# A fused hybrid layer on one core: attention heads laid out in four bands of rows, so that two 64-row products stand side by side

### What is the reference?

```
qkv = x @ Wqkv                          # x: layer norm of the residual
logits = einsum('bihd,bjhd->bhij', q, k) / sqrt(8)
logits = logits + SLOPES[:, None, None] * (j - i), masked to j <= i
attn = softmax(logits)
out = einsum('bhij,bjhd->bihd', attn, v) @ Wout
x = x + out
# then: top 2 of 8 experts for each row of layernorm(x)
```

### What does the change do?

Heads are laid out in four bands of 32 rows (SPAN), one head a band, and two slots: slot s of the query matrix holds the heads with g % 2 = s. A product for the scores or the maxima takes one half of the rows (PAIR, 64 rows, two bands), and the two halves write different banks (5 and 6, or 2 and 3). The scores' last bank, 7, is written by both halves, with a wait on the first in between. The maxima of a quarter come in two passes over banks 2 and 3 in place of three passes over alternating banks: first the later 128 queries (two banks of 512 columns), then the earlier ones (256 columns in each bank); VectorE reduces both banks in one instruction a pass, with other work put between the passes. The second pass waits for the reduction of the first. The weighting of quarter G is issued after the scores of quarter G+1, the output steps move a quarter later, and the output projection goes to the next body, so the pipeline has one body more. The split of the queries and keys goes from quarter 0 to quarter 1 on VectorE, and the store after it with it. Routing of a group is done one sequence later, and the third group of rows is sent in the shared stage, ahead of the fourth.

```diff
@@ -52,6 +52,7 @@
 GRP = 8
 NGRP = NT // GRP
 ROUTED_IN_ATTENTION = NGRP - 1
+SENT_IN_ATTENTION = ROUTED_IN_ATTENTION - 1
 STRIDE = NT * P + TS
 SPARE = SLOTS - 2 * NT * P // TS
...
@@ -990,8 +991,9 @@
 
     def dispatch_first(pool, g, tiles=range(GRP)):
 
-        done = g - part.first
-        pool.wait_ge(placed, done + 1)
+        done = g - part.sent_first
+        if g >= part.first:
+            pool.wait_ge(placed, g - part.first + 1)
...
@@ -1138,8 +1140,9 @@
                 s = slice(tiles[0], tiles[-1] + 1)
                 nc.gpsimd.tensor_tensor(m.rstd[:, s], m.vareps[:, s], t.MHALF[:, s], ALU.pow).then_inc(rstd, 1)
             route.clear(pool)
-            for g in groups:
-                pool.wait_ge(rows_set, g - first + 1)
+            for g in range(SENT_IN_ATTENTION, NGRP):
+                if g >= first:
+                    pool.wait_ge(rows_set, g - first + 1)
...
@@ -1693,12 +1696,12 @@
         OT = [carve(F32, HG, SEQ) for _ in range(2)]
         ATT = carve(F32, TPB, D)
         ATH, ATL = carve(F16, SEQ), carve(F16, SEQ)
-        MX = carve(F32, 2, TPB, GH, 2)
-        M16 = carve(F16, 2, TPB, GH, 2, 2)
-        MROW = [carve(F16, SEQ) for _ in range(2)]
+        MX = carve(F32, 2, TPB, 2, GH)
+        M16 = carve(F16, 2, TPB, 2, GH, 2)
+        MROW = [carve(F16, 2, SEQ) for _ in range(2)]
         RC = carve(F32, TPB, NH)
         at[0] = max(at[0], routed.words)
-        QPAD = [carve(F16, HG, GH, SEQ) for _ in range(3)]
...
@@ -1727,16 +1734,16 @@
         batches = batch_norm_program(nc, t, sem, route, 0)
         row_stats, turned_batch = sem("row_stats"), sem("turned_batch")
 
-        STAGES = {b: (0 <= b < NB, -1 <= b < NB - 1, b < NB - 2, 1 <= b) for b in range(-2, NB + 1)}
+        STAGES = {b: (0 <= b < NB, -1 <= b < NB - 1, b < NB - 2, 1 <= b <= NB, 2 <= b) for b in range(-2, NB + 2)}
 
...
         def gate_group(b):
 
-            return (b - 5) // 4 if b >= 5 and (b - 5) % 4 == 0 and (b - 5) // 4 < ROUTED_IN_ATTENTION else None
+            return (b - 6) // 4 if b >= 6 and (b - 6) % 4 == 0 and (b - 6) // 4 < ROUTED_IN_ATTENTION else None
 
...
@@ -1753,27 +1760,27 @@
             def load_qk(c):
 
                 sp.wait_ge(dense_out[c % 2], 48 * (c // 2 + 1))
-                after(sp, st_mm, 4 * (c - 2))
+                after(sp, st_mm, 8 * (c - 2))
                 q, k = (t.dram["spread"][c % 3][i] for i in range(2))
-                sp.dma_start(KST[c % 3].bitcast(F32), k.rearrange("c d g G n -> (c d g) G n")).then_inc(qk_in[c % 3], 16)
+                sp.dma_start(KST[c % 3].bitcast(F32).rearrange("p G n -> p (G n)"),
+                             k.rearrange("c d g G n -> g (c d) (G n)")).then_inc(qk_in[c % 3], 16)
                 q = q.rearrange("c d g G n -> g (c d) G n")
                 for g in range(GH):
-                    sp.dma_start(QPAD[c % 3][g:P:GH, :, g, :].bitcast(F32), q[g]).then_inc(qk_in[c % 3], 16)
+                    sp.dma_start(QPAD[c % 3][SPAN * g:SPAN * g + SPAN, g % 2, :, :].bitcast(F32), q[g]).then_inc(qk_in[c % 3], 16)
 
             def spread_m(c, r, h):
                 after(sp, mrow_set, 2 * c + h + 1)
                 for g in range(GH):
-                    row = GH * 26 + g
-                    sp.dma_start(QPAD[c % 3][row:row + GH + 1:GH, 2 * h:2 * h + 2, g, :],
-                                 MROW[h][4 * g:4 * g + 4, :]).then_inc(mrow_in[h], 16)
+                    row = SPAN * g + MAX_ROW
+                    sp.dma_start(QPAD[c % 3][row:row + 2, g % 2, 2 * h:2 * h + 2, :],
+                                 MROW[h][2 * g:2 * g + 2]).then_inc(mrow_in[h], 16)
 
...
@@ -1806,11 +1813,11 @@
             for c in range(NB - 1):
                 pool.wait_ge(row_stats, c + 1)
                 batches.gpsimd(pool, c)
-                if c >= 5 and (c - 5) % 4 == 0:
-                    route.dispatch_first(pool, (c - 5) // 4)
-                if c >= 6 and (c - 6) % 4 == 0:
-                    route.dispatch_second(pool, (c - 6) // 4)
-            route.sent_all(pool, ROUTED_IN_ATTENTION)
+                if c >= 6 and (c - 6) % 4 == 0 and (c - 6) // 4 < SENT_IN_ATTENTION:
+                    route.dispatch_first(pool, (c - 6) // 4)
+                if c >= 7 and (c - 7) % 4 == 0 and (c - 7) // 4 < SENT_IN_ATTENTION:
+                    route.dispatch_second(pool, (c - 7) // 4)
...
-            def maxima(c, r, G, blocks):
-                if G == 0 and 0 in blocks:
+            def maxima(c, G, tile):
+
+                first = 1 - tile
+                if G == 0 and first == 0:
                     after(pe, qk_in[c % 3], 80 * (c // 3 + 1))
-                for k in blocks:
-                    n = 3 * G + k
-                    bank = ps[2 + n % 2]
-                    after(pe, m_red, 12 * c + n - 1)
-                    if k == 0:
-                        pe.matmul(bank, IDB, MASKB.rearrange("p g n -> p (g n)"), start=True, stop=False)
-                        for g in range(GH):
-                            ins = pe.matmul(bank[:, P * g:P * g + P], QPAD[c % 3][:, G, g, 0:P], KST[c % 3][:, G, 0:P],
-                                            start=False, stop=(g == GH - 1))
-                    else:
-                        out = bank.rearrange("p (h t n) -> p h t n", t=TPB, n=P)
-                        pe.matmul(out[:, :, 1, :], IDB, MASKB[:, 0:2, :], start=True, stop=False, skip_group_check=True)
-                        for h in range(2):
-                            g = 2 * (k - 1) + h
-                            for tile in range(TPB):
-                                ins = pe.matmul(out[:, h, tile, :], QPAD[c % 3][:, G, g, P:2 * P],
-                                                KST[c % 3][:, G, P * tile:P * tile + P], start=False,
-                                                stop=(h == 1 and tile == 1), skip_group_check=True)
-                    ins.then_inc(m_mm, 1)
+                after(pe, m_red, 8 * c + 2 * G + first)
+                keys, queries = P * tile + P, slice(P * tile, P * tile + P)
+                for a in range(2):
+                    out = ps[2 + a][:, 0:2 * keys].rearrange("p (s n) -> p s n", n=keys)[:, :, P * tile:P * tile + P]
+                    pe.matmul(out, IDB, MASKB[:, 0:2, :], start=True, stop=False, skip_group_check=True)
+                for s in range(2):
+                    for a in range(2):
+                        ins = pe.matmul(ps[2 + a][:, keys * s:keys * s + keys], QPAD[c % 3][PAIR[a], s, G, queries],
+                                        KST[c % 3][PAIR[a], G, 0:keys], start=False, stop=(s == 1), skip_group_check=True)
+                ins.then_inc(m_mm, 1)
 
...
@@ -1871,10 +1872,20 @@
                 for a in range(2):
                     out = ps[5 + a].rearrange("p (h t n) -> p h t n", t=TPB, n=P)
                     pe.matmul(out[:, :, 0, :], IDB, MASKT[:, 0:2, :], start=True, stop=False, skip_group_check=True)
-                    pe.matmul(ps[5 + a], KST[b % 3][:, G, 0:P], QPAD[b % 3][:, G, 2 * a:2 * a + 2, :], start=False, stop=True,
-                              skip_group_check=True)
-                pe.matmul(ps[7], IDB, MASKT.rearrange("p g n -> p (g n)"), start=True, stop=False)
-                pe.matmul(ps[7], KST[b % 3][:, G, P:2 * P], QPAD[b % 3][:, G, :, P:2 * P], start=False, stop=True).then_inc(st_mm, 1)
+                pe.matmul(ps[7], IDB, MASKT.rearrange("p g n -> p (g n)"), start=True, stop=False, skip_group_check=True)
+
+                def early(a):
+                    return pe.matmul(ps[5 + a], KST[b % 3][PAIR[a], G, 0:P], QPAD[b % 3][PAIR[a], :, G, :], start=False,
+                                     stop=True, skip_group_check=True)
+
+                def late(a):
+                    return pe.matmul(ps[7][:, SEQ * a:SEQ * a + SEQ], KST[b % 3][PAIR[a], G, P:2 * P],
+                                     QPAD[b % 3][PAIR[a], :, G, P:2 * P], start=False, stop=True, skip_group_check=True)
+                late(1).then_inc(st_mm, 1)
+                early(0)
+                early(1)
+                pe.wait_ge(st_mm, 8 * b + 2 * G + 1)
+                late(0).then_inc(st_mm, 1)
 
...
@@ -1882,7 +1893,7 @@
                 if G == 0:
                     after(pe, vset, b + 1)
                 if G % 2 == 0:
-                    after(pe, ot_set, 2 * b - 1 + G // 2)
+                    after(pe, ot_set, 2 * b + G // 2)
                 half = ps[4][:, SEQ * (G % 2):SEQ * (G % 2) + SEQ]
                 for g in range(GH):
...
@@ -1929,51 +1940,52 @@
                             route.logits_taken(pe, gate_group(b - 1))
                         if rank_group(b - 1) is not None:
                             route.ranks_taken(pe, rank_group(b - 1))
-                        after(pe, mrow_set, 2 * b + 1)
+                        after(pe, vset, b + 1)
                         turn_maxima(b, 1)
                     if G == 2 and first:
+                        after(pe, mrow_set, 2 * b + 2)
```

(193 more changed lines are left out.)

13 lines of the change are left out of this document (5 added, 8 removed).

### Where does the old version spend its time?

The page is one execution under the profiler, slowest core; times in us unless marked ns, Lnnn a source line. Parts: engine busy times, 40 slices in busy tenths (PEclk is TensorE's granted clock), DMA queues, the critical chain, the costliest instruction groups (busy, mean ns, idle before and its releaser), DMA issues. The chain is left out here.

```text
span 1053.4 us, 21196 instructions
## 1 busy us (share of the span) xinstructions
PE 712.2 (68%) x7378; PEld 509.0 (48%) x7378; DVE 642.8 (61%) x1459; ACT 445.2 (42%) x873; POOL 481.3 (46%) x569
## 2 busy tenths in 40 slices
PE   0469747721888981468998867866852787988860
PEld 0254325420776871245556544544530566867650
DVE  6989976612665763865666645744721865755655
ACT  5542475510544442554555434433541333443433
POOL 2136768874476764100212342244153362755660
PEclk9969978865998996679999988988985998988885
DMA  9300013324333233212222221222101303333407
GB/s 291 85 14 1 0 41 81 74 59 45 61 77 73 64 60 137 86 38 57 57 67 57 70 60 44 60 62 61 48 26 30 55 29 67 67 72 64 75 23 239
DMA packets 137507, 70.45 MB, mean 67 GB/s; under 512 B 89237, under 2 KB 126619, under 8 KB 137400
## 3 DMA queue, kind: packets, MB, share of 16 engines
q1 hardware_dynamic: 113646, 44.16, 18.9%
q0 software_dynamic: 9088, 16.88, 5.5%
q10 hardware_dynamic: 14672, 8.06, 2.8%
HBM read 26.61 MB, written 30.50 MB: 54 GB/s over the span
## 5 line engine op out<-in xcount | busy, mean ns | idle before, releaser
L2106 DVE TENSOR_REDUCE ARENA<-banks 128x2 f32<-128x512 f32 (+1 forms) x192 | 126.7, 687 | 119.2 <-PE banks L1844 81.7
L1429 ACT ACTIVATE ARENA<-banks,ARENA 128x256 f32<-128x256 f32 x312 | 122.0, 475 | 170.5 <-PE banks L1392 87.2
L1390 PE MATMUL banks<-ARENA,W1H 128*128 128x256 f16 x312 | 90.6, 290 | 59.1 <-DMA ARENA<-slots 45.4
L1404 PE MATMUL banks<-W2L,ARENA 128*128 x624 | 120.9, 228 | 10.3 <-issue 8.3
L1380 POOL DMA_INDIRECT expert_out_g<-ARENA x78 | 93.7, 1201 | 73.7 <-DVE ARENA L1442 52.5
L2028 ACT ACTIVATE ARENA<-banks 128x1536 f32<-128x1536 f32 x64 | 92.0, 1437 | 82.2 <-PE banks L1877 52.4
L1405 PE MATMUL banks<-W2H,ARENA 128*128 x624 | 119.9, 227 | 5.3 <-issue 5.1
L1406 PE MATMUL banks<-W2H,ARENA 128*128 x624 | 119.8, 227 | 4.1 <-issue 4.1
L1380 POOL DMA_INDIRECT expert_out_f<-ARENA x78 | 96.5, 1238 | 54.3 <-DVE ARENA L1442 32.0
L1461 DVE CAST ARENA<-ARENA 128x1024 f16<-128x1024 f32 x78 | 55.5, 711 | 84.6 <-ACT ARENA L1429 60.1
L1463 DVE TENSOR_TENSOR ARENA<-ARENA 128x1024 f16<-128x1024 f32 x78 | 95.6, 1226 | 2.7
(11 more groups left out here) (318 smaller groups left out, 1914.1 us busy)
## 6 DMA issues: line engine op xcount, KB each, us to landing
spread<-ARENA ACTq DMA_DIRECT2D x48, 128.0 KB, 2.0
ARENA<-expert_out_f SPq DMA_DIRECT2D x8, 512.0 KB, 7.0
ARENA<-spread SPq DMA_DIRECT2D x16, 256.0 KB
ARENA<-spread SPq DMA_DIRECT2D x64, 64.0 KB
ARENA<-expert_out_g SPq DMA_DIRECT2D x8, 512.0 KB, 7.1
XT<-in_w SPq DMA_DIRECT2D x10, 256.0 KB, 7.5
slots<-EMPTY SPq DMA_DIRECT2D x16, 129.0 KB
ARENA<-in_w SPq DMA_DIRECT2D x8, 256.0 KB, 6.9
```

Of the source, the lines that this page charges most:

```text
L1390: pe.matmul(out, t.W1H[:, e, ms], XST[i][:, 0], start=True, stop=False)
L1404: pe.matmul(out, hh, t.W2L[:, e, m, :], start=(m == 0), stop=False)
L1429: ins = nc.scalar.activation(HF[i % 2][:, m], UP[i % 2][:, m], ACT.Gelu, bias=BIAS[i % 4][:, m:m + 1], scale=1.0 / WS)
L2106: dve.tensor_reduce(out, src, AX.X, ALU.max).then_inc(m_red, 1)
```

### How long did it take before?

| | |
|---|---|
| time, median of 3 | 1063.81 us (1059.87 to 1067.15) |
| the profiled execution: time, span | 1055.14 us, 1053.4 us |
| TensorE busy in the span | 712.2 us (68%) |
| VectorE busy | 642.8 us (61%) |
| ScalarE busy | 445.2 us (42%) |
| GpSimd busy | 481.3 us (46%) |
| granted TensorE clock, mean | 0.858 |
| attention pipeline: first and last scores product (L1877) | 456.4 us, 778.9 us |
| first instructions of the shared stage | 809 us |

### What was expected?

TensorE was taken to set the attention's pace, 16.04 us busy of 17.40 a sequence. From 1063.8 us, 5 came off for the attention and 9 for the third group, giving 1050 us, range 1026 to 1080.

### Did it help?

Slower: a run takes 2.9% more time than it did.

The changed kernel takes 1095.94 us (median; 1082.71 to 1100.82), the kernel before 1063.76 us in the same ten rounds: a ratio of 1.0288, 95% interval 1.0241 to 1.0334. It is slower by 2.9%, some 31 us, where 1.3% faster was forecast.

A forecast was written before the change was run, and what follows sets the result against it.

The forecast's parts named there:

- Side by side products save 0.64 us a quarter, 2.5 a sequence: Attention, TensorE: scores and maxima each give up 768 columns a quarter if two 64-row products overlap, saving 2.5 us a sequence.
- the rival that named no overlap at all, with 1090 us: Attention, TensorE: halves do not overlap, products cost as before, added waits stay, near 1090 us; slower by over 1%: 0.21.
- The later split and store keep ScalarE from the exponential of quarter 2: 0.7 us a sequence: Attention, ScalarE: later split and store delay quarter 2's exponential, and transposed maxima closely follow the reduction; 0.7 us more.
- 1.5 us a sequence of longer waits for the reduction between two passes over the same banks: Attention, maxima: second pass waits for a 1024-column reduction of 1.2 us, partly filled by other work; 1.5 us a sequence lost.
- Sending the third group in the shared stage: 9 us net: Attention's end and shared stage: later sending frees about 8 us, perhaps a 4.98 us wait; 2 to 4 return; net 9.

### Why was the prediction wrong?

The measured time is 1095.94 us against 1063.76 before, 31 us more, where 14 us less was forecast. The main cause: the saving of 40 us on TensorE that was to pay for the new waits came out at nothing, and the costs came. Over six undisturbed sequences TensorE is busy 16.2 us a sequence in the kernel before, and 16.1 us at the same full clock with the new products (in the run with the split put back), while a sequence went from 17.9 to 21.2 us. Of the costs, 17 us come from one reordering, the later split of queries and keys.

- **"Side by side products save 0.64 us a quarter, 2.5 a sequence": this step failed.** The products do run side by side; the rival that named no overlap at all, with 1090 us, came near the time for another reason. What failed is the price, worked out from columns alone. A quarter's scores take 1.09 us from the first mask to the next instruction; in the kernel before they took 1.09 us in one quarter and 1.19 in the next, and with the new order but over all 128 rows they take 1.19. So of the 0.32 us that 768 columns should save, at most 0.10 is left: about 0.09 goes into the change from the 128-row masks to 64-row products (0.31 us from mask to product where it was 0.22), and about 0.11 into the last product of 256 columns, which waits for the other half because both end in one bank, and runs alone. The products for the maxima take 1.19 us a quarter where they took 1.12: two passes mean two such changes into 64-row products and two back, and these cost more than the 0.32 us of columns. The Trainium skill, "TensorEngine Tiling (Array Packing)", section "Key Properties", says that "Mode switching requires drain" and that tiles operate independently; the trace agrees with both, with 0.09 us for the switch. Here, short products of 128 to 512 columns, with a 128-row mask ahead of each set, switch too often to gain.

- **"The later split and store keep ScalarE from the exponential of quarter 2: 0.7 us a sequence": right in kind, too small.** With projection, copy and split put back a quarter the kernel took 1078.5 us, 17 us less (14 by the ratios), and TensorE idled 3.2 us in an undisturbed sequence where it idled 4.3. (The sequence is 1.8 us shorter, but the rest of that goes with the granted clock, 0.96 in the profiled execution of the changed kernel and 1.00 here.) ScalarE's list is in order: the stores wait for VectorE's split, and the exponential waits behind the stores, 4.2 us after its scores were done in the sequence looked at. TensorE then waits 0.77 us for the split in every undisturbed sequence, and up to 1.28 us for the exponential in the three of six in which the third store took 1.4 to 2 us. The same step alone in the kernel before made it slower by 1.1% (0.4 to 1.8).

- **"1.5 us a sequence of longer waits for the reduction between two passes over the same banks": right in size where nothing is being routed or sent.** Without the late split, idle time on TensorE is 3.2 us a sequence against 1.7 before, 1.5 more. Of that, TensorE's waits for the reduction make 1.1 (first before, then with the split back, six sequences in all: us, times, longest):

```profile
PE banks L1848 <- DVE ARENA L2106: 8.3, 18, 0.5
```

```profile
PE banks L1850 <- DVE ARENA L2119: 14.8, 24, 0.9
```

  With the weighting moved between the passes the wait fell, over the whole attention, from 34.1 to 5.9 us, but 16.3 us of waiting for the queries and keys from DRAM took its place (1.0 us before that move), and the kernel gained about 5 us only, with intervals that overlap. So the wait was the limit for less than 1 us a sequence, and the way of queries and keys through DRAM stood close behind it. That this way is the next limit is read from the trace; no run shortened it.

- **"Sending the third group in the shared stage: 9 us net": right.** Alone in the kernel before it gave 7.5 us (2 to 10). In the changed kernel, where routing comes a sequence later, putting it back cost 16.6 us.

The sum then closes roughly: 17 us for the late split, 22 for what is left in the attention without it, 7.5 given back by the third group, 31 or 32 in all. The forecast had the late split at 11 us, the waits of the passes at 24 and the third group at 9; it let a saving of 40 us over 16 sequences (2.5 x 16), worked out from columns alone, stand against costs of 35, and the saving was nil.

What stays open: the 22 us are only in part explained. With the split back, 14 sequences take 22.5 us longer than before in the traces, 8.3 of it in the six undisturbed ones, where the waits above account for it, and 14.2 in the eight in which rows are routed and sent. In those eight TensorE's waits for the reduction fell, from 38.8 to 16.0 us; its idle time is 5.4 us more all the same, and its busy time 8.9 us more at a granted clock of 0.88 against 0.91. Waits of up to 8 us that no instruction in the trace ends also fall there, in every kernel here (in the kernel before four of the exponential, 29.8 us in all; with the split back four of TensorE at the scores, 19.2 us, and one of the exponential, 7.5). Their sum is not larger in the slower kernel, so they don't explain the difference; no run took these eight sequences apart.

### What carries over to other kernels?

Price a smaller product shape by the starts in a timeline, with the changes of shape in it, not by its columns: here a change of shape and a wait for a shared bank took all of what the columns gave. Whether a longer row of products of one shape would have paid, no run shows. When a step is moved later, follow it through the in-order list of each engine it touches; a store that waits for another engine, put ahead of the instruction that TensorE needs next, cost 17 us here, the dearest single step that a run took apart. And a wait that is filled gives back only the distance to the next limit: 28 us of waiting went, and about 5 us of time.

### What did the runs show of the hardware?

- Two 64-row products that write different banks start within 0.01 us of each other and overlap; the change from a 128-row product to them added 0.09 us (0.31 us from mask to product, 0.22 without the change).
- A reduction of 1024 columns from two banks took 1.23 us, one of 512 took 0.69: joining two saved 0.15 us on VectorE. In this kernel it also cost TensorE the chance to refill one bank while the other was reduced.
- The three stores of queries and keys usually take 1.4 us of ScalarE's list (0.37, 0.49 and 0.52), but the third took 1.36 to 1.97 us in three of six undisturbed sequences of the changed kernel, and at most 0.73 us with the split put back. Why is not shown.
- The mean granted clock of six undisturbed sequences was 0.96 in the changed kernel, 1.00 before and with the split put back, 0.99 in the changed kernel with the third group sent in the attention again (4.3 us idle a sequence, as in the changed kernel), and 0.97 with the weighting moved (2.4 us idle). It does not follow the idle time, and what lowered it is not shown.
